# Cross-attention: values as weights in 128x32 pieces, and another order of SyncE's loads

### Which function is being tuned?

```python
x = rmsnorm(hidden_states, norm_w)
q = (x @ wq.T).reshape(B, L, NH, HD)              # NH = 16 heads of HD = 16
k = (memory_tokens @ wk.T).reshape(B, M, NH, HD)
v = (memory_tokens @ wv.T).reshape(B, M, NH, HD)
attn = jnp.einsum('blhd,bmhd->bhlm', q, k) * scale
attn = jnp.where(memory_mask[:, None, None, :], attn, -jnp.inf)
attn = jnp.nan_to_num(jax.nn.softmax(attn, axis=-1), nan=0.0)
out = jnp.einsum('bhlm,bmhd->blhd', attn, v).reshape(B, L, C) @ wo.T
return jax.nn.sigmoid(x @ wg.T) * out
```

### What was edited?

The values become the weights, in pieces of 128x32 (16 values of one head, 16 ones), one piece per column group of 32; the probabilities of that head are moved through them, 64 columns each. The products come out turned, so ScalarE copies them to SBUF and TensorE turns them back, one tile later; VectorE then adds them. The weighted sums shrink from 33 columns per pair of heads to 17. SyncE's loop loads keys, then values, then the bias row, each behind its own wait. VectorE reads the plan's next batch number before the present one, and that of the tile before after the shift. The gate's products use other banks. At the end the sums are scaled first and then spread to the two heads.

```diff
@@ SyncE @@
                 with sp.Fori(0, n_tiles) as i:
                     n_next = tile(i + 1)
                     n_last = tile(i + 2)
+                    sp.wait_ge(k0_projected, i + 2)
+                    load_ctx(n_last, ctx_k, ctx_k_loaded)
+                    sp.wait_ge(v0_projected, i + 1)
+                    load_ctx(n_next, ctx_v, ctx_v_loaded)
                     sp.wait_ge(scored, i + 1)
                     load_bias(n_next)
-                    sp.wait_ge(v0_projected, i + 1)
-                    load_ctx(n_next, ctx_v, ctx_v_loaded)
-                    sp.wait_ge(k0_projected, i + 2)
-                    load_ctx(n_last, ctx_k, ctx_k_loaded)
@@ TensorE @@
+                def turn_products(i):
+                    pe.wait_ge(o_cols_ready, i + 1)
+                    for m in range(DC):
+                        mm = pe.transpose(bank[2][:, m * P:(m + 1) * P], o_cols[:, m * P:(m + 1) * P], ident)
+                    mm.then_inc(o_turned, 1)
+
                 with pe.Fori(0, n_tiles) as i:
                     scores(i + 1)
                     for m in range(DC):
                         pe.wait_ge(exped, 2 * i + m + 1)
-                        if m == 1:
+                        if m == 0:
                             pe.wait_ge(o_added, i + 1)
+                        else:
+                            pe.wait_ge(o_cols_ready, i + 1)
                         for g in range(4):
                             mm = pe.transpose(bank[2 + m][:, g * P:(g + 1) * P], probs0[:, 4 * m + g, :], ident)
                         mm.then_inc(turned, 1)
                     project_keys(i + 2)
+                    pe.wait_ge(pT_act, 2 * i + 1)
+                    turn_products(i)
                     project_values(i + 1)
                     pe.wait_ge(pT_act, 2 * i + 2)
-                    for g in range(G0):
-                        w = 2 * HD0 + 1
-                        mm = pe.matmul(bank[3][:, g * w:(g + 1) * w], probs0T[:, g, :], v0[:, g, :], start=True, stop=True)
+                    for m in range(DC):
+                        for h in range(2):
+                            for q in range(4):
+                                g = q * DC + m
+                                mm = pe.matmul(bank[3][q * QR:(q + 1) * QR, (2 * m + h) * S:(2 * m + h + 1) * S], v0[:, g, h, :],
+                                               probs0T[:, g, h * S:(h + 1) * S], start=True, stop=True, skip_group_check=True)
                     mm.then_inc(attended, 1)
@@ ScalarE @@
+                def copy_products(i):
+                    act.wait_ge(attended, i + 1)
+                    act.activation(o_cols[:], bank[3][:, 0:2 * P], ACT.Copy).then_inc(o_cols_ready, 1)
...
+                    copy_products(i)
                     copy_v(i)
@@ VectorE @@
                     highest(i + 1)
-                    b, b_next = batch_of(i), batch_of(i + 1)
+                    b_next, b = batch_of(i + 1), batch_of(i)
                     shift(i + 1, b_next)
-                    v.wait_ge(o_added, i + 1)
-                    v.tensor_tensor(o, o, alpha[:].unsqueeze(2).broadcast_to([P, G0, 2 * HD0 + 1]), ALU.mult)\
-                     .then_inc(o_scaled, 1)
-                    v.wait_ge(o_scaled, i + 2)
-                    v.wait_ge(attended, i + 2)
-                    v.tensor_tensor(o, o, bank[3][:, 0:G0 * (2 * HD0 + 1)].rearrange("p (g j) -> p g j", g=G0), ALU.add)\
-                     .then_inc(o_added, 1)
+                    b_last = batch_of(i - 1)
+                    v.wait_ge(o_scaled, i + 1)
+                    add_products(i, b_last)
+                    o = rows_of(b)
+                    v.wait_ge(o_added, i + 2)
+                    v.tensor_tensor(o, o, alpha[:].rearrange("p (q m) -> p m q", m=DC).unsqueeze(3).broadcast_to([P, DC, 4, HD0 + 1]),
+                                    ALU.mult).then_inc(o_scaled, 1)
```

More of the change, by code:

```diff
@@ L196, in build @@
         k0T = sb("k0T", [P, DC, P])
-        v0 = sb("v0", [P, G0, 2 * HD0 + 1])
+        v0 = sb("v0", [P, G0, 2, 2 * HD0])
+        o_cols = sb("o_cols", [P, 2 * P])
         probs0 = sb("probs0", [P, G0, P])
@@ L204, in build @@
         alpha = sb("alpha", [P, G0])
-        o_run = sb("o_run", [P, B, G0, 2 * HD0 + 1])
+        o_run = sb("o_run", [P, B, DC, 4, HD0 + 1])
         l_inv = sb("l_inv", [P, B, G0])
@@ L241, in build @@
         o_added = sem("o_added")
+        o_cols_ready = sem("o_cols_ready")
+        o_turned = sem("o_turned")
         attended = sem("attended")
@@ L686, in l0_xattn @@
                     project_keys(i + 2)
+                    pe.wait_ge(pT_act, 2 * i + 1)
+                    turn_products(i)
                     project_values(i + 1)
                     pe.wait_ge(pT_act, 2 * i + 2)
-                    for g in range(G0):
-                        w = 2 * HD0 + 1
-                        mm = pe.matmul(bank[3][:, g * w:(g + 1) * w], probs0T[:, g, :], v0[:, g, :], start=True, stop=True)
+                    for m in range(DC):
[4 more added lines that the diff above has]
+                                               probs0T[:, g, h * S:(h + 1) * S], start=True, stop=True, skip_group_check=True)
                     mm.then_inc(attended, 1)
+                pe.wait_ge(pT_act, 2 * n_tiles)
+                pe.wait_ge(o_added, n_tiles + 1)
+                turn_products(n_tiles)
                 pe.wait_ge(k0_ready, n_tiles + 2)
                 for i in range(TT):
-                    if i == 2:
-                        pe.wait_ge(o_added, n_tiles + 1)
                     for c in range(DC):
-                        mm = pe.matmul(bank[2 + i // 2][:, i % 2 * D:(i % 2 + 1) * D], xnT[:, c, i * P:(i + 1) * P], w0[:, 1, c, :],
+                        mm = pe.matmul(bank[6 + i // 2][:, i % 2 * D:(i % 2 + 1) * D], xnT[:, c, i * P:(i + 1) * P], w0[:, 1, c, :],
                                        start=(c == 0), stop=(c == DC - 1))
@@ L1164, in copy_v @@
                     act.wait_ge(attended, i + 1)
-                    act.activation(v0[:, :, 0:2 * HD0].rearrange("p (q m) j -> p q m j", m=DC),
-                                   bank[1][:, 0:D].rearrange("p (m q j) -> p q m j", m=DC, q=4), ACT.Copy)\
-                       .then_inc(v0_ready, 1)
+                    for m in range(DC):
+                        c = act.activation(v0[:, :, :, 0:HD0].rearrange("p (q m) h j -> p m q h j", m=DC)[:, m],
+                                           bank[1][:, m * P:(m + 1) * P].rearrange("p (q h j) -> p q h j", q=4, h=2), ACT.Copy)
+                    c.then_inc(v0_ready, 1)
+                def copy_products(i):
+                    act.wait_ge(attended, i + 1)
+                    act.activation(o_cols[:], bank[3][:, 0:2 * P], ACT.Copy).then_inc(o_cols_ready, 1)
                 copy_k(0)
@@ L1184, in l0_xattn @@
                     copy_k(i + 2)
+                copy_products(n_tiles)
                 act.wait_ge(gate_projected, 1)
                 for i in range(2):
-                    e = act.activation(gate[:, 2 * i:2 * i + 2, :].rearrange("p t f -> p (t f)"), bank[2 + i], ACT.Exp, scale=-1.0)
+                    e = act.activation(gate[:, 2 * i:2 * i + 2, :].rearrange("p t f -> p (t f)"), bank[6 + i], ACT.Exp, scale=-1.0)
                 e.then_inc(gate_exp, 1)
@@ L1484, in l0_xattn @@
                 v.memset(m_run[:], NEG)
-                v.memset(v0[:, :, 2 * HD0:], 1.0)
+                v.memset(v0[:, :, :, HD0:], 1.0)
+                v.wait_ge(q0T_ready, 2)
+                v.memset(bank[3][:, 0:2 * P], 0.0).then_inc(attended, 1)
                 chain(v.memset(o_run[:], 0.0))
@@ L1515, in shift, with rows_of, add_products @@
                     v.tensor_tensor(m_old, m_old, m_tile[:], ALU.max).then_inc(step_ready, 1)
+                def rows_of(b):
+                    return o_run[:, bass.ds(b, 1), :, :, :].rearrange("p o m q j -> p (o m) q j")
+                def add_products(i, b):
+                    o = rows_of(b)
+                    v.wait_ge(o_turned, i + 1)
+                    v.tensor_tensor(o, o, bank[2][:, 0:2 * P].rearrange("p (m q j) -> p m q j", m=DC, q=4)[:, :, :, 0:HD0 + 1], ALU.add)\
+                     .then_inc(o_added, 1)
                 highest(0)
@@ L1522, in l0_xattn @@
                     highest(i + 1)
-                    b, b_next = batch_of(i), batch_of(i + 1)
-                    o = o_run[:, bass.ds(b, 1), :, :].rearrange("p o g j -> p (o g) j")
+                    b_next, b = batch_of(i + 1), batch_of(i)
                     shift(i + 1, b_next)
-                    v.wait_ge(o_added, i + 1)
-                    v.tensor_tensor(o, o, alpha[:].unsqueeze(2).broadcast_to([P, G0, 2 * HD0 + 1]), ALU.mult)\
-                     .then_inc(o_scaled, 1)
-                    v.wait_ge(o_scaled, i + 2)
-                    v.wait_ge(attended, i + 2)
-                    v.tensor_tensor(o, o, bank[3][:, 0:G0 * (2 * HD0 + 1)].rearrange("p (g j) -> p g j", g=G0), ALU.add)\
```

(26 more changed lines are left out.)

### What does the profiler show before the change?

One profiled execution on the slowest core, in us unless ns is written; L12 is line 12 of the kernel. 1 busy time (PEld: TensorE's weight loads), 2 busy tenths in 40 slices (PEclk: granted clock), 3 DMA queues, 4 the chain that ended last, 5 costly groups with the idle time before them and its releaser, 6 DMA issues.

```text
span 1011.6 us, 26788 instructions
## 1 busy us (share of the span) xinstructions
PE 926.7 (92%) x11104; PEld 636.3 (63%) x11104; DVE 424.0 (42%) x910; ACT 430.6 (43%) x749; POOL 34.2 (3%) x56
## 2 busy tenths in 40 slices
PE   3899998799999799799999999999999995769997
PEld 1899998476777555356666666666666664545554
DVE  4577668444453534422323232323232322434534
ACT  1566662222232212355565555566566563322110
POOL 0111110000000000000000000000000000300000
PEclk9999998799999889989999999999999998778999
DMA  3222222012112003132323233333242313000321
GB/s 110 53 58 58 58 58 95 1 42 83 41 41 88 0 24 122 21 70 44 78 54 76 62 75 65 75 65 75 53 85 47 72 21 101 1 1 32 94 62 36
DMA packets 57522, 58.16 MB, mean 57 GB/s; under 512 B 13148, under 2 KB 53596, under 8 KB 56284
## 3 DMA queue, kind: packets, MB, share of 16 engines
q1 hardware_dynamic: 57436, 56.87, 23.7%
HBM read 41.81 MB, written 0.52 MB: 42 GB/s over the span
## 4 chain that ended last, share of the span: by engine, by line
PE 79%; ACT 6%; DVE 5%; DMA 4%; issue 2%; SPq 2%; POOL 0%; DVEq 0%; POOLq 0%; ACTq 0%
PE banks L912 10%; PE banks L782 9%; PE banks L859 8%; PE banks L880 6%; PE banks L927 6%; PE banks L729 6%; PE banks L789 4%; PE banks L691 4%; DMA qaT<-r_heads 4%; ACT wa L1260 3%; PE banks L766 3%; PE banks L747 3%; PE banks L684 3%; PE banks L638 2%; PE banks L647 2%
## 5 line engine op out<-in xcount | busy, mean ns | idle before, releaser
L1260 ACT ACTIVATE wa<-banks 128x1024 f32<-128x1024 f32 x192 | 186.2, 1022 | 134.7 <-PE banks L912 134.7
L912 PE MATMUL banks<-q1bd,k1n 32*128 32x256 f32 (+1 forms) x1664 | 120.6, 404 | 11.5 <-ACT wa L1260 6.0
L880 PE MATMUL banks<-w,big 128*32 128x256 f32 x1664 | 109.3, 381 | 0.0
L859 PE MATMUL banks<-big,w 128*32 128x384 f32 (+1 forms) x1024 | 103.4, 523 | 0.0
L927 PE MATMUL banks<-wa,big 128*32 128x128 f32 x3072 | 101.5, 273 | 0.0
L912 PEld LDWEIGHTS banks<-q1bd,k1n 32*128 32x128 f32 (+1 forms) x1664 | 74.9, 182 | 36.2 <-ACT wa L1260 14.1
L927 PEld LDWEIGHTS banks<-wa,big 128*32 128x32 f32 x3072 | 87.5, 110 | 15.3 <-issue 1.0
L782 PE MATMUL banks<-xnT,wgu 128*128 128x512 f32 (+1 forms) x200 | 92.6, 617 | 0.0
L880 PEld LDWEIGHTS banks<-w,big 128*32 128x32 f32 x1664 | 50.0, 110 | 58.7 <-issue 38.0
L1614 DVE COPY big<-banks 128x256 f32<-128x256 f32 x100 | 42.4, 424 | 100.5 <-PE banks L880 99.7
L782 PEld LDWEIGHTS banks<-xnT,wgu 128*128 128x128 f32 (+1 forms) x200 | 37.7, 190 | 46.7 <-issue 46.1
(11 more groups left out here) (250 smaller groups left out, 1228.5 us busy)
## 6 DMA issues: line engine op xcount, KB each, us to landing
big<-in_ctxT SPq DMA_DIRECT2D x24, 384.0 KB, 4.3
qaT<-r_heads SPq DMA_DIRECT2D x96, 96.0 KB, 3.2
wa<-in_wa SPq DMA_DIRECT2D x8, 1024.0 KB, 4.9
wgu<-in_gu SPq DMA_DIRECT2D x17, 256.0 KB, 2.7
big<-in_ctxT SPq DMA_DIRECT2D x8, 512.0 KB, 4.7
qaT<-r_heads SPq DMA_DIRECT2D x32, 128.0 KB, 3.9
ctx_k<-in_ctxT SPq DMA_DIRECT2D x27, 128.0 KB, 2.1
ctx_v<-in_ctxT SPq DMA_DIRECT2D x26, 128.0 KB, 2.0
```

The source lines that it names most:

```text
L859: mm = pe.matmul(key_bank(n, m)[own, 0:w], w1[:, 1, c, m * P + q * QR:m * P + (q + 1) * QR], ctxc[j][:, :, c, :], start=(c == 0), stop=(c ...
L880: mm = pe.matmul(value_bank(b, t)[own], ctxc[j][:, t - CHUNK[j], c, own], w1[:, 2, c, :], start=(c == 0), stop=(c == DC - 1), skip_group_c ...
L912: mm = pe.matmul(bank[4 + q][0:keys, m * 256:(m + 1) * 256], k1n[j % 2][own, m, o:o + keys], q1bd[u][own, m, :, :].rearrange("p h q -> p ( ...
L1260: act.activation(p1_half(t, m)[0:keys, :], pair[2 + m][0:keys, :], ACT.Exp, scale=HD1 ** -0.5).then_inc(p1_ready, 1)
```

### What were the times without the change?

| | before |
|---|---|
| median of 3 runs | 1012.12 us (1011.58 to 1012.14) |
| profiled execution | 1013.47 us, its span 1011.6 us |
| TensorE busy | 926.7 us (92%) |
| VectorE busy | 424.0 us (42%) |
| ScalarE busy | 430.6 us (43%) |

### Faster or slower?

The edit cost 12.4% of the run time.

The kernel takes 1140.22 us (median of 4 runs, 1130.43 to 1143.1) against 1012.13 us; the ratio of the means is 1.124, with a 95% interval of 1.116 to 1.131. It is 128 us slower, outside the range that was given.

What follows compares the result with a forecast made beforehand. TensorE was taken to bound the loop; the late bias load would lengthen its period from 5.15 to 7.23 us, 52 us over 25 tiles, on 1012.13 us. Forecast 1066 us, 8 in 10 between 1050 and 1105; slower by over 0.2%: 94%.

Steps and rivals of the forecast that it cites:

- The wait: SyncE's loop, bias row loaded last: scores start 3.52 us after the value projection, 0.72 us to issue plus 2.8 to land.
- the term for TensorE's clock: Tile loop: TensorE idling about 2.5 us per tile could lower its clock and stretch the period; no separate size given.
- two things that could stretch it: Loop period: bias row landings at 3.4 us (15 us more), and a lower TensorE clock from idling.
- The period at the full clock: Tile loop: 7.23 us instead of 5.15, from 3.52 us of wait and 3.71 us of TensorE work.
- 3.71 us of TensorE work per tile: From the scores' start to the next end of value projection: 3.45 us, plus 0.26 us for the turning.
- the sum of 1012 and 52 us: Whole kernel: the time before, 1012.13 us, plus 2.08 us per tile over 25 tiles, 52 us.
- The other stretch: Loop's bias row load: landing 3.4 us after issue instead of 2.8, 15 us more.
- The gain of the pieces: Loop's products: at most 1.08 us instead of 1.70, less 0.26 for turning; 0.36 us per tile, 9 over 25 tiles.
- The way to the other side: Loop: bias row still lands behind the products, so only 0.36 us per tile counts: 1003 us; faster by over 0.2%: 4%.

### Why was the prediction wrong in size and right in direction?

The main cause of the 128 us: SyncE's loop now issues the bias row's load last, behind the value projection, though the next scores need that row almost at once. The scores start 3.5 us behind the value projection in each tile, TensorE stands idle for 2.95 us of them, and then does most of its work at half its clock. With the bias load put first again, and the rest of the change kept, the kernel takes 1004.05 us instead of 1140.22 us; with nothing but the new order of loads put into the kernel before, it takes 1105.39 us (one run). Somewhat under half of the loss is the wait and somewhat over half the clock: with matmuls that nobody reads filling the wait, the clock was 1.00 in the middle of the loop, which cost 56 us more than before instead of 125 us.

- **The wait was foreseen, and its size too.** The prediction put the scores 3.52 us behind the value projection: 0.72 us of SyncE's two issues and 2.8 us to landing. The trace after has 3.53 us, with a landing of 2.8 us. The Trainium skill says in DMA: Bandwidth & Descriptors (Rules for kernel authors) to issue a transfer early and to wait for it late, so that its fixed cost overlaps with compute. The traces agree: before the change, with the load issued right behind the scores, no transfer is on the loop's chain of waits, and the same 2.8 us are on it when the load comes last.
- **The step that failed is the term for TensorE's clock.** The prediction let the period be 7.23 us at the full clock, and named a lower clock as one of two things that could stretch it, within 1105 us. The term should have stood in the likeliest case: the loop takes 10.12 us per tile after the change and 7.35 us with the wait filled and the clock at 1.00, so the clock costs 2.77 us per tile, 69 us in all. The period at the full clock was right within 0.12 us. The prediction did read the page's clock line, but put no price on it: of the seven slices with 5 to 7 tenths busy, five had 7 or 8 tenths of clock and two had 9, averages that do not give the cost of a pause in every period. An estimate from its own numbers was at hand: its 3.71 us of TensorE work per tile at half the clock would take up to 3.71 us more, 93 us in all. It also put the pause at 2.5 us, with the products at their upper bound, where 2.95 us came. And the forecast of 1066 us stands 2 us above the sum of 1012 and 52 us without a term for them. The Trainium skill describes, in TensorE: Matmul & The Clock Gate (HAM oscillation — how this bites in real kernels), a matmul loop that waits for a DMA in each step and starts each step throttled. The trace after agrees: 0.50 is granted from about the start of the scores on, as from 116 us.
- **The other stretch did not come.** Landings of the bias row at 3.4 us were allowed for; the longest was 3.0 us.
- **The gain of the pieces was bounded too loosely, without effect on the result.** The new products were taken as at most 1.08 us and take 0.58 us. After the change they run inside the wait. With the bias load first, 0.52 us per tile is what the loop gains on average, not the 0.36 us of the prediction; a further 0.27 us or so per tile is lost in a pause of TensorE before the scores. The bias row lands 0.4 to 0.5 us ahead of those scores; whether it or something else makes the pause, these runs leave open.
- **The way to the other side had the right price, in part by luck.** It was put at 1003 us, 9 us faster, if the row landed in time; the kernel with the bias load first takes 1004.05 us, 5.7 us less than the kernel before beside it. Its loop ends 13 us earlier, more than was counted, but its end comes only 10.6 us earlier by the spans of the two profiled executions.
- **What the loop doesn't explain.** The spans of before and after differ by 129.6 us, the loop by 125 us. The remainder of about 5 us is less than the 13 us between the fastest and the slowest of the four runs. Most of it lies in the last 140 us, which the change doesn't touch: where the second layer's self-attention first turns its probabilities (875.6 us before, 1001.1 us after), the kernel after is 125.5 us late. Its cause was not followed; with the wait filled the end comes some 9 us later than the loop's cost.

### What carries over to other kernels?

When the order of loads in a queue is changed, ask of each load how soon its reader comes after the wait ahead of it, and put first the one whose buffer comes free first or whose reader comes soonest. A small load behind a late wait can put its latency into every round: 32 KB here added 2.2 us to each period, apart from the clock. When a change brings a pause into every period of a TensorE-bound loop, count work between the pauses at half the clock in the likeliest case: pauses of 1.9 and 2.95 us brought it here, pauses of 0.3 us did not. Faster matmuls that run inside the wait count for nothing until the wait is gone.

### What was not expected of the hardware?

- A pause of 1.9 us per period came with a lower clock. With the new order of loads in the kernel before, TensorE stood idle from 103.0 to 104.9 us, worked at 1.00, and was granted 0.66 in the microsecond from 106 us and 0.50 in the next. The page of that kernel shows 7 and 8 tenths in the whole loop.
- The clock fell about when work began again and not when it stopped: 1.00 in the idle stretch from 115 to 116 us, and 0.50 from 116 us on. So the 1.00 granted in that idle stretch said nothing of the work behind it.
- Work for nothing can pay: six unread matmuls per tile took 62 us off the changed kernel. With the transfer issued early instead, and no such matmuls, the time was 74 us lower still.
